# Rewriting a chunked ridge-attention layer: folded projections, triangular inverses, one ring of PSUM banks

## The diff under test

Nearly the whole program is replaced. It computes the same function in another way:

- Queries are no longer projected. The basis Y of each head's rank-8 space is multiplied into Wq (`left_out`), its counterpart Z into Wo (`right_out`); for each chunk the 256x256 operator that maps the normalized tokens to the attention output is summed in PSUM (`operator`) and applied once (`attend`).
- The blocks are inverted as triangular factors: a pivot updates only the rows below it, beside an identity that grows into the inverse factor (`pivot`). G^-1 is the product of the factor with itself; there is no refinement.
- Heads are taken singly, 64 rows by 64 columns, in opposite quarters of the array (`heads`); the rank-8 parts use 32-column groups.
- Two chunks are solved at a time. Keys have two places, values one; the tiles of complements and of solves are single and are loaded whole, when the matmuls that read the last ones are done.
- The feed-forward part is in f32, 512 tokens at a time. ScalarE makes nearly all copies out of PSUM; VectorE adds the second bias.
- Every engine runs a written-out list of steps; PSUM is a ring of three banks for projections and feed-forward, one double bank (`wide`) and three single ones.

```diff
--- before.py
+++ after.py
 F32 = mybir.dt.float32
-F16 = mybir.dt.float16
...
+PASSES = [(0, 0), (0, 1), (1, 0), (0, 2), (1, 1), (0, 3), (1, 2), (1, 3)]
...
+PE_ORDER = """
...
+K:30.0 K:30.1 V:29.0 V:29.1 G:30 C:29 K:31.0 K:31.1 V:30.0 G:31 V:30.1 C:30 V:31.0 V:31.1 X1:0 C:31 GI:0 W:0
+WT:0 Y:0 Z:0 LM:0 R:0 X1:1 GI:1 W:1 WT:1 Y:1 Z:1 LM:1 R:1 X1:2 GI:2 W:2 WT:2 Y:2 Z:2 LM:2 R:2 X1:3 VS:8 GI:3
+ST:8 W:3 WT:3 Y:3 VS:9 LM:3 Z:3 ST:9 R:3 VS:10 ST:10 VS:11 ST:11 X1:4 GI:4 RP:0 W:4 RP:1 AU:0 WT:4 AU:1 RP:2
+AT:0 Y:4 AU:2 Z:4 LM:4 R:4 AT:1 X1:5 AT:2 GI:5 RP:3 W:5 AU:3 WT:5 AT:3 RP:4 Y:5 AU:4 Z:5 LM:5 R:5 AT:4 X3:0.0
+X1:6 X3:0.1 GI:6 H:0.0 H:0.1 W:6 H:0.2 H:0.3 WT:6 H:0.4 H:0.5 Y:6 H:0.6 H:0.7 Z:6 LM:6 X1:7 O:0.0 GI:7 R:6 O:0.1
...
+    place, uses, ringed = {}, {}, 0
+    for unit in steps(PE_ORDER):
+        if unit[0] in RING:
+            where, ringed = ringed % 3, ringed + 1
+        else:
+            where = "wide" if unit[0] in WIDE else "small" if unit[0] in SMALL else "sum" if unit[0] == "AU" else "tok"
+        place[unit] = (where, uses.get(where, 0))
+        uses[where] = uses.get(where, 0) + 1
...
+        bank = {n: ps(f"ring{n}", BANK) for n in range(3)}
+        bank["wide"] = ps("wide", 2 * BANK)
+        for name in ("small", "sum", "tok"):
+            bank[name] = ps(name, BANK)
...
+        keys = sb("keys", [P, 2, HEADS * HD])
+        vals = sb("vals", [P, HEADS * HD])
+        gram, cross = sb("gram", [P, 2, PAIRS, HD]), sb("cross", [P, 2, PAIRS, HD])
...
+        xx, bd = sb("xx", [P, 2, PAIRS, P]), sb("bd", [P, 2, PAIRS, HALF])
+        comp = sb("comp", [P, 2, PAIRS, HD])
+        qs, t1 = sb("qs", [P, 2, PAIRS, HD]), sb("t1", [P, 2, PAIRS, HALF])
+        xf, c2 = sb("xf", [P, 2, PAIRS, HD]), sb("c2", [P, 2, PAIRS, HD])
...
+            def load_lanes(n):
+                which, b = PASSES[n]
+                chunks = slice(CPB * b, CPB * (b + 1))
+                if n >= 2:
+                    sp.wait_ge(scaled, n - 1)
+                for k in range(2):
+                    sp.wait_ge(gram_stored[k], 16 * (CPB // 2) * (b + 1))
+                if which:
+                    sp.wait_ge(comp_stored, 16 * (TWOS // BATCH) * (b + 1))
+                rows = (g_d, st_d)[which][chunks].rearrange("c h (s r) n -> (c h s) r n", s=2)
+                load(ax[:, n % 2, :, 0:HALF], rows[:, HALF * which:HALF * (which + 1), 0:HALF]
+                     ).then_inc(lanes_loaded[n % 2], 16)
...
+            def load_sides(q):
+                b = 2 * q // CPB
+                sp.wait_ge(inv_stored, 16 * (PASSES.index((0, b)) + 1))
+                sp.wait_ge(eyes_set, 6)
+                if q:
+                    computed(sp, "ST", q - 1)
+                src = inv_d[0][2 * q:2 * q + 2].rearrange("c h s a i j -> s a i (c h) j")
+                for s in range(2):
+                    dst = xx[half(s, HALF)].rearrange("p u h n -> p (u h) n")
+                    load(dst[:, :, 0:HALF], src[s, 1]).then_inc(sides_loaded, 16)
+                    load(dst[:, :, 3 * HALF:P], src[s, 0]).then_inc(sides_loaded, 16)
+                load(bd[:].rearrange("p u h n -> p (u h) n"), g_d[2 * q:2 * q + 2].rearrange(
+                    "c h r n -> r (c h) n")[:, :, HALF:HD]).then_inc(sides_loaded, 16)
...
+            def load_solve(q):
+                b = 2 * q // CPB
+                sp.wait_ge(inv_stored, 16 * (PASSES.index((1, b)) + 1))
+                sp.wait_ge(eyes_set, 6)
+                sp.wait_ge(minv_zeroed, 16)
+                for k in range(2):
+                    sp.wait_ge(cross_stored[k], 16 * (q + 1))
+                if q:
+                    computed(sp, "W", q - 1)
+                    computed(sp, "WT", q - 1)
+                src = inv_d[1][2 * q:2 * q + 2].rearrange("c h s a i j -> s a i (c h) j")
+                for s in range(2):
+                    low = slice(HD * s + HALF, HD * (s + 1))
+                    load(qs[low].rearrange("p u h n -> p (u h) n")[:, :, HALF:HD], src[s, 1]).then_inc(solve_loaded, 16)
+                    load(xf[low].rearrange("p u h n -> p (u h) n")[:, :, HALF:HD], src[s, 0]).then_inc(solve_loaded, 16)
+                load(t1[:].rearrange("p u h n -> p (u h) n"), st_d[2 * q:2 * q + 2].rearrange(
+                    "c h r n -> r (c h) n")[:, :, HALF:HD]).then_inc(solve_loaded, 16)
+                load(c2[:].rearrange("p u h n -> p (u h) n"), c_d[2 * q:2 * q + 2].rearrange(
+                    "c h r n -> r (c h) n")).then_inc(solve_loaded, 16)
...
+            def key(c, j):
+                src, done = begin("K", c, j)
+                if c >= 2:
+                    computed(act, "G", c - 2)
+                    computed(act, "C", c - 2)
+                S.copy(keys[:, c % 2, BANK * j:BANK * (j + 1)], src[:]).then_inc(done, 1)
...
+            def inverse(q):
+                src, done = begin("GI", q)
+                if q:
+                    computed(act, "WT", q - 1)
+                    computed(act, "W", q - 1)
+                else:
+                    for i in range(4):
+                        computed(act, "WQ", i)
+                S.copy(gi.rearrange("p u h n -> p (u h n)"), src[:]).then_inc(done, 1)
...
+            def pivot(n, k):
+                a, r = ax[:, n % 2], rd[:, n % 2, k:k + 1]
+                at = note(V.reciprocal(r, a[:, k, k:k + 1]))
+                dve.wait_ge(swept, at)
+                parts = [(k + 1, 16), (16, HALF)] if k < 15 else [(k + 1, HALF)] if k < HALF - 1 else []
+                used, made = 0, []
+                for r0, r1 in parts:
+                    rows, cols = r1 - r0, HALF + k + 1 - r0
+                    t = outer[:, used:used + rows * cols].rearrange("p (i j) -> p i j", i=rows)
+                    used += rows * cols
+                    at = note(V.scalar_tensor_tensor(
+                        out=t, in0=a[:, k, r0:r1].unsqueeze(2).broadcast_to([P, rows, cols]), scalar=r,
+                        in1=a[:, k, r0:HALF + k + 1].unsqueeze(1).broadcast_to([P, rows, cols]),
+                        op0=ALU.mult, op1=ALU.mult))
+                    made.append((t, r0, r1, at))
+                ends = []
+                for t, r0, r1, at in made:
+                    dve.wait_ge(swept, at)
+                    rest = a[:, r0:r1, r0:HALF + k + 1]
+                    ends.append(note(V.tensor_tensor(rest, rest, t, ALU.subtract)))
+                if ends:
+                    dve.wait_ge(swept, ends[0] if k < 15 else ends[-1])
...
+            def add_bias2(g):
+                dve.wait_ge(normed3, g + 1)
+                dve.wait_ge(b2_loaded, 16)
+                V.tensor_tensor(x2[:, g % 2], x2[:, g % 2], b2r[:].unsqueeze(1).broadcast_to([P, GROUP, DM]), ALU.add
+                                ).then_inc(biased, 1)
...
+            def rows_times(dst, done, c, weight, j):
+                g, k = c // GROUP, c % GROUP
+                for t in range(KT):
+                    copied(pe, "XT", g, t)
+                    ins = mm(dst[:], xt[:, g % 2, t, P * k:P * (k + 1)], weight[:, t, BANK * j:BANK * (j + 1)],
+                             start=t == 0, stop=t == KT - 1)
+                ins.then_inc(done, 1)
...
+            def head_products(dst, done, c, other):
+                for h in range(PAIRS):
+                    for s in range(2):
+                        cols = slice(HD * (2 * h + s), HD * (2 * h + s + 1))
+                        ins = mm(dst[half(s), HD * h:HD * (h + 1)], keys[:, c % 2, cols], other[:, cols], start=True, stop=True)
+                ins.then_inc(done, 1)
...
+            def cross_of(c):
+                dst, done = begin("C", c)
+                for j in range(2):
+                    copied(pe, "K", c, j)
+                    copied(pe, "V", c, j)
+                head_products(dst, done, c, vals[:])
...
+            def heads(dst, done, size, left, right_of):
+                for u in range(2):
+                    for h in range(PAIRS):
+                        for s in range(2):
+                            at = size * (PAIRS * u + h)
+                            ins = mm(dst[half(s), at:at + size], left(s, u, h), right_of(s, u, h), start=True, stop=True)
+                ins.then_inc(done, 1)
...
+            def side(q):
+                dst, done = begin("VS", q)
+                pe.wait_ge(sides_loaded, 80 * (q + 1))
+                pe.wait_ge(eyes_set, 6)
+                heads(dst, done, HALF, lambda s, u, h: xx[half(s, HALF), u, h, 0:HD],
+                      lambda s, u, h: bd[half(s, HALF), u, h])
...
+            def complement(q):
+                dst, done = begin("ST", q)
+                copied(pe, "VS", q)
+                for u in range(2):
+                    mm(by_head(dst[:])[:, u, :, 0:HALF], take[:], bd[:, u], start=True, stop=False, skip_group_check=True)
+                    for h in range(PAIRS):
+                        for s in range(2):
+                            at = HD * (PAIRS * u + h)
```

(149 more changed lines are left out.)

1886 lines of the change are left out of this document (649 added, 1237 removed).

## What the kernel has to compute

```python
# L0_attn: x [4, 1024, 256]; 16 heads of 64, chunks of 128 tokens, rank 8
xn = layernorm(layernorm(x)) * ln_g + ln_b
q, k, v = xn @ Wq, xn @ Wk, xn @ Wv                 # per batch and head, 8 chunks of 128
def step(S, qkv):
    Qc, Kc, Vc = qkv                                # [128, 64] each
    G = Kc.T @ Kc + 1e-4 * I
    W = solve(G, Kc.T @ Vc)
    U = I[:, :8]
    for _ in range(2):
        U, _ = qr(W @ U)
    S_new = 0.9 * S + U @ (U.T @ W)
    return S_new, 0.125 * (Qc @ S_new)
x2 = x + layernorm(x) + o @ Wo
# L0_ffn: w1 [1024, 256], w2 [256, 1024], each replaced by alpha * sign(w), alpha = mean |w| of a row
h = gelu(layernorm(x2) @ bw1.T + b1)
out = x2 + h @ bw2.T + b2
```

## Where the time went without the edit

| | |
|---|---|
| time, median of 3 runs | 1702.07 us (1680.34 to 1703.43) |
| profiled execution, span | 1697.8 us |
| TensorE matmul, busy | 1484.1 us (87%), 11874 instructions |
| TensorE weight load, busy | 1230.6 us (72%), overlaps the matmuls |
| VectorE, busy | 966.5 us (57%), 3058 instructions |
| ScalarE, busy | 622.8 us (37%), 1354 instructions |
| GpSimd, busy | 146.6 us (9%) |
| memory | 138.93 MB moved, mean 82 GB/s |
| chain that ended last | PE 43%, issue 37%, DVE 12%, DMA 3% |

### One profiled run, no edit

One profiled execution on the slowest core, in us unless ns is written; L12 is line 12 of the kernel. 1 busy time (PEld: TensorE's weight loads), 2 busy tenths in 40 slices (PEclk: granted clock), 3 DMA queues, 4 the chain that ended last, 5 costly groups with the idle time before them and its releaser, 6 DMA issues.

```text
span 1697.8 us, 32970 instructions
## 1 busy us (share of the span) xinstructions
PE 1484.1 (87%) x11874; PEld 1230.6 (72%) x11874; DVE 966.5 (57%) x3058; ACT 622.8 (37%) x1354; POOL 146.6 (9%) x160
## 2 busy tenths in 40 slices
PE   3998987994599997689976999999999999988887
PEld 2665655663477775579865988888888898977775
DVE  6725938999756775755789235767232222153333
ACT  4443443442144443213332333344333343333333
POOL 5410010010200102000100200000200000000000
PEclk9999996996599997556796666978777789788987
DMA  7742333324342435331215221321321232201110
GB/s 257 240 150 85 99 108 79 97 93 87 75 97 72 104 84 105 69 89 46 61 30 116 73 49 48 80 63 52 102 48 51 64 76 57 64 30 60 45 60 10
DMA packets 248931, 138.93 MB, mean 82 GB/s; under 512 B 138016, under 2 KB 234400, under 8 KB 248864
## 3 DMA queue, kind: packets, MB, share of 16 engines
q1 hardware_dynamic: 241952, 116.84, 26.5%
q0 software_dynamic: 6912, 21.24, 4.4%
HBM read 79.04 MB, written 58.98 MB: 81 GB/s over the span
## 4 chain that ended last, share of the span: by engine, by line
PE 43%; issue 37%; DVE 12%; DMA 3%; ACT 2%; POOL 1%; SPq 1%; DVEq 0%; POOLq 0%; ACTq 0%
PE bank L1267 10%; PE bank L1273 5%; DVE outer L1036 4%; DVE work L1040 3%; PE bank L1260 3%; PE bank L1483 3%; PE bank L1463 3%; PE bank L1452 3%; PE bank L1474 2%; PE bank L1419 2%; PE bank L1379 2%; PE bank L1410 2%; PE bank L1433 1%; PE bank L1401 1%; PE bank L1499 1%
## 5 line engine op out<-in xcount | busy, mean ns | idle before, releaser
L1036 DVE TENSOR_TENSOR outer<-work,prow 128x496 f32<-128x496 f32 (+1 forms) x512 | 255.3, 541 | 0.0
L1040 DVE TENSOR_TENSOR work<-work,outer 128x496 f32<-128x496 f32 (+1 forms) x512 | 248.8, 528 | 0.1
L1267 PE MATMUL bank<-wqkv,xnt 128*128 128x512 f32 x512 | 239.3, 614 | 2.8 <-ACT xnt L778 2.8
L1267 PEld LDWEIGHTS bank<-wqkv,xnt 128*128 128x128 f32 x512 | 95.3, 195 | 106.3 <-issue 102.5
L859 ACT ACTIVATE kv<-bank,b1c,alpha 128x128 f32<-128x128 f32 x256 | 96.5, 458 | 100.8 <-PE bank L1401 100.8
L1419 PE MATMUL bank<-wo,kv 128*128 128x256 f32 x512 | 125.6, 392 | 9.0 <-DVE early L1151 9.0
L1273 PEld LDWEIGHTS bank<-xnt,wqkv 128*128 128x128 f32 x1024 | 119.3, 192 | 11.8 <-issue 11.5
L1273 PE MATMUL bank<-xnt,wqkv 128*128 128x128 f32 x1024 | 121.6, 276 | 0.0
L1138 DVE TENSOR_TENSOR early<-bank,gct 128x512 f32<-128x512 f32 x32 | 22.1, 692 | 164.4 <-PE bank L1474 164.4
L1419 PEld LDWEIGHTS bank<-wo,kv 128*128 128x128 f32 x512 | 95.0, 194 | 27.7 <-issue 16.4
L1433 PE MATMUL bank<-gct,pbd 128*128 128x64 f32 x512 | 69.9, 295 | 48.1 <-DMA sbd<-inv_d 48.1
(11 more groups left out here) (147 smaller groups left out, 2390.0 us busy)
## 6 DMA issues: line engine op xcount, KB each, us to landing
q_d<-qt SPq DMA_DIRECT2D x32, 512.0 KB, 2.9
gc_d<-gc SPq DMA_DIRECT2D x32, 512.0 KB, 3.3
gct<-gc_d SPq DMA_DIRECT2D x32, 512.0 KB, 4.6
qt<-q_d SPq DMA_DIRECT2D x32, 512.0 KB
gbd<-gc_d SPq DMA_DIRECT2D x64, 128.0 KB, 4.7
early<-in_L_attn_x_dram POOLq DMA_DIRECT2D x8, 512.0 KB, 6.1
xhat_d<-early POOLq DMA_DIRECT2D x8, 512.0 KB, 3.5
res_d<-early POOLq DMA_DIRECT2D x8, 512.0 KB, 5.2
```

Of the source, the lines that this page charges most:

```text
L1036: V.tensor_tensor(t, src[:, 0, r0 + 1:r1 + 1].unsqueeze(2).broadcast_to([P, rows, cols]), prow[:, r0 + 1:n].unsqueeze(1).broadcast_to([P, ...
L1040: V.tensor_tensor(dst[:, r0:r1, r0:n - 1], src[:, r0 + 1:r1 + 1, r0 + 1:n], tiles[m], ALU.subtract).then_inc(swept, 1)
L1267: ins = mm(dst[:], xnt[:, par, t], wqkv[:, n // 2, t, (n % 2) * BANK:(n % 2 + 1) * BANK], start=t == 0, stop=t == KT - 1)
```

## On the chip

Faster: a run takes 32.6% less time than it did.

The kernel after takes 1139.51 us, the median of 4 runs (1131.95 to 1148.10), where the kernel before takes 1702.65 us (1680.34 to 1703.43). The ratio is 0.674, with a 95% interval of 0.666 to 0.683.

A forecast was written before the change was run, and what follows sets the result against it. TensorE was taken to bound the kernel: 1,085 us of matmuls, some 55 for a lower clock, and waits of 80, 80 and 70 came to about 1,370 us. The prediction was 1,350 us, between 1,200 and 1,500.

The forecast's parts named there:

- 1,085 us of matmuls: TensorE's matmuls over all 32 chunks: 34 us a chunk, 1,085 us in all.
- a lower clock: TensorE in the kernel after: a lower clock adds some 55 us to the matmuls.
- 230 us of waits: Added waits: 80 us for ScalarE's copies in solves, 80 for single-tile loads, 70 for start and tail.
- 30 to 50 ns a record: Single-head matmuls, 64 by 64: estimated cost of a record when neighbours overlap; 13.5 us a chunk.
- the way to a slower kernel: Rival: single-head matmuls don't overlap, 130 ns a record, 29 us more a chunk, 2,250 us; chance of slower 0.03.
- the single heads: About 161 single-head matmuls a chunk, 322 records, estimated at 13.5 us.
- the rank-8 products: Rank-8 products in four column groups: 2.8 us a chunk.
- the wide ones: Keys, values, feed-forward, operator, attention and transposes, the matmuls that stay wide: 17.6 us a chunk.
- Start and tail: The start and tail of the kernel after: they add 70 us.
- Copies by ScalarE: Solves begin with little beside them, and each goes through eight copies by ScalarE: 80 us.
- Loads of the single tiles: Single tiles load after the last solve's reads: 6,144 packets, 11.5 us a solve, half covered; 80 us.
- Sweeps of 50 us a pass: VectorE's shrunken sweeps: some 50 us a pass, 400 in all, hidden behind TensorE.

## Review

### Why the prediction was right in direction and too high in time

The direction was right, and so was the mechanism named for it: TensorE bounds both kernels, and the new one gives it less time's worth of work. The forecast added 1,085 us of matmuls, 55 us for a lower clock and 230 us of waits, 1,370 us, and gave 1,350 us with 1,200 as the lower end. The time came to 1139.5 us. Three steps failed. The waits were put at 230 us, and TensorE was idle for 112. The lower clock was added to a sum that needed no addition, 55 us. And costs of groups that overlap were added as if they stood one after the other, 58 us.

**The main cause of the gain.** The matmuls of single heads overlap, because neighbours stand in opposite corners or in opposite column halves of the array. The new kernel has 10,240 such records, in rows of 33 to 42 ns of busy time a record. With the loops turned, so that neighbours stand in one corner or one half and nothing else differs, the kernel took 1608.3 us in place of 1139.5. That takes back 469 of the 563 us. An estimate splits this: busy time in a stretch times the granted clock there counts as work at the full clock, the rest of the busy time as lost to the lower clock. Of the 476 us between the two profiled executions, 231 are then work and 257 the lower clock that came with the order, less 12 us of idle time. The other way round, the old kernel with only its five products of a solve split into opposite corners took 1520.0 us, 172 us less than the kernel before beside it. These sizes depend on what is around them and do not add up to the gain. What they show is that without the overlap the rewritten program is only 5% faster than the old one. How the rest divides was not separated.

The prediction estimated 30 to 50 ns a record, and 13.5 us a chunk; the rows give 12.3 us. As the way to a slower kernel it named matmuls that don't overlap, at 130 ns a record and 2,250 us. In one corner a record took 59 ns at the full clock, and 61 to 91 ns by row over the whole run. That rival's premise did not hold, and its price was 1.4 to 2.2 times the measured one.

The Trainium skill, page "TensorEngine Tiling (Array Packing)", section "Tiling Modes", says that different tiles can load weights and multiply in parallel. By that statement neighbours in different tiles should overlap, and the trace agrees: 32 records of 64 weight columns took 1.15 us where neighbours changed sides and 1.90 us where they did not.

**The sum of the matmuls.** The prediction added up rows to 1,085 us, and the rows of the kernel after add up to 1,081 us. That they agree so well is in part luck: the single heads were put 39 us too high, the rank-8 products 20 us and the wide ones 16 us too low. But TensorE's busy time is 1,023 us, because a group starts while the one before still runs, and each row counts the shared time. The step that failed is taking the sum of rows for a span: 58 us too much.

**The lower clock, 55 us.** The 1,081 us of the rows contain what the kernel after loses to its clock, 59 us by the estimate. So the forecast's 1,085 us left nothing to add for it. In part the clock was in its prices already: the products with 256 columns were read at clocks of 0.72 and 0.81, where they cost 245 ns a record, for 224 in the kernel after. The products with 512 columns were not, they ran at 0.92 and cost 467 ns, for 479 after. And against the kernel before the clock went up, not down: to 0.97 in 885 of the 1,135 us. The loss to the clock fell from 261 to 59 us by the same estimate. This was not foreseen as a gain, and it is more than a third of the 563 us. It follows the kind of work: in the new kernel with its heads in one corner the clock fell to 0.69 from 250 to 850 us, with TensorE busy for 562 of those 600 us, so idle time alone does not make it. Giving the old kernel's solve opposite corners lifted its middle stretch from 0.72 to 0.79 and its last from 0.81 to 0.91. What in the work the clock answers to was not separated further, and stays open.

**Waits, 230 us.** TensorE is idle for 112 us. Start and tail were put at 70 us and take 41: 38 us in the first 50 us and 3 us behind the last matmul. Copies by ScalarE were put at 80 us; the waits on them, apart from the start, come to 45 us, since little stands beside them only in the first four solves and in one late one. Loads of the single tiles were put at 80 us. TensorE waited 19 us for them, five times in all, and once for another load, 4 us:

```profile
PE small L1004 <- DMA bd<-g_d: 10.0, 3, 5.6
PE small L1004 <- DMA c<-c_d: 8.8, 2, 4.6
...
PE small L1092 <- DMA resl<-res_d: 3.9, 1, 3.9
```

(Total us, times, longest.) The estimate was 11.5 us for a load of which half is covered; the largest piece lands 6.2 us after its issue (median), and other work covers it in nearly every solve. With this piece in long rows, 57,000 packets fewer, the kernel took 1090.8 us for 1093.5, and the intervals of the two overlap. The mechanism was right in each case and the size 1.7 to 4.2 times too large. These waits are 118 us of what the forecast's own sum of 1,370 us had too much, the clock 55, and the sum of rows 58.

**VectorE.** Sweeps of 50 us a pass that hide behind TensorE: a pass has 49 us of products, subtractions and reciprocals, and with the first two left out the kernel takes 1140.8 us. That was right. In the old kernel, too, leaving them out gave 13 us of 1,684. The halved time of VectorE is a side effect of the rewrite, not a source of its gain.

**What the forecast did not weigh: less work does not come through one to one.** Leaving out 195 us of refinement in the old kernel gave 111 us, leaving out 91 us of queries gave 53 us; idle time rose by 19 and 31 us. Overlap gave more than its rows, 172 us for 131, as the clock rose with it.

### What to carry to other kernels

Where small systems fill only a part of TensorE's array, order the matmuls so that neighbours stand in different corners or column groups: that order alone was worth 469 us of 1,608 here, with no instruction more or less. When you add up rows for a forecast, add the work first, take off what neighbouring groups share, and look at which clock the rows were read before you add anything for the clock. Look last at the first 50 us: moving two jobs that nothing needed yet out of the start, with a small change of VectorE's order, gave 28 us, more than the 19 us of waits for single buffers that looked dangerous in the diff.

### What the runs showed of the hardware that was not expected

- The cost of a single-head record does not depend on the columns that it moves, up to 64: 64 records of 64x64 weights took 2.08 us with 64 columns, 2.06 us with 32, 2.04 us with 8; in one corner 3.76, 3.71 and 3.69 us. The Trainium skill, page "TensorEngine Tiling (Array Packing)", section "Instruction Overhead", says that a matmul of one column has the latency of one with 60; the rows agree. So the basis product with its 8 columns costs as much as the inverse with its 64.
- Corners overlap: 64 records of 64 by 64 weights and 64 columns took 2.08 us in alternating corners and 3.76 us in one. Column halves overlap as well: with all 128 rows in use and 64 weight columns, 32 records took 1.15 us alternating and 1.90 us in the same half. For 32-column groups, four matmuls in a row in one group cost 167 ns a record and two in a row 67 ns, with 256 columns moved; a turn through the four groups at every matmul cost 78 and 61 ns in these two places.
- The clock can be low on a busy engine: 0.69 over 600 us in which TensorE was busy for 94% of the time. At the lower of its two levels, 1.2 GHz, where the granted clock was 0.50, 64 records in alternating corners took 3.6 us in place of 2.1.
